# Third layer of a fused convolution block: t's squares in PSUM, three output pieces summed with x3 on TensorE, six stores

## The chip, the cores and the metric

The kernel runs on one core of one Trainium2 chip. The metric is the device time of one execution in microseconds, as the median of several runs. A profiled execution gives a trace with a span (first to last instruction) and its own time.

## The reference

One image x of 256 channels by 32x32 goes through four layers. Only the last is touched:

```
t, p, g = Wt @ x, Wp @ x, Wg @ x            # 128 channels each, x is here the third layer's output (x3)
att_k   = sum(alpha_k p^k g), k = 0, 1, 2   # over channels and pixels
y       = sum_k att_k alpha_k t^k           # quadratic in t, elementwise
z       = Wz @ y                            # 256 channels
out     = (z - mean(z)) * rsqrt(var(z) + 1e-5) * gn_w + gn_b + x     # mean, var over all of z
```

## The kernel before

Five instruction streams are written out by hand and joined by semaphores; each engine runs its own in order. C = 256 channels are two blocks (m = 0, 1) of 128 partitions; the 1024 pixels are two halves (hs) of 512 or four quarters (qs) of 256. x3 is kept as a sum x3_h + x3_l (high and low part) for the fp32r products.

The last stage, by stream:
- **TensorE (L1195 to L1256).** `layer3(h, q, n)` makes half h of projection q (g, p, t) in three products n (w_h x_h, w_l x_h, w_h x_l), each of two matmuls, into the banks L3_BANKS. For the second half g and p alternate, so that both end late. `att_sum(h)` adds the attention sums across partitions into ATT_BANK; the second call (L1236) comes after all of t's second half. Six warming matmuls follow (WARM_Z3), then gram products U = (Wz Wz^T) y by quarter (L1249), from which the variance is taken without z itself; then the sums (L1252, L1255) and eight z3 pieces (L1242).
- **ScalarE (L574 to L608).** Copies g (with a row sum), copies t to t3 and squares it to t3q in SBUF, makes two of four quarters of lin = cf1 t + cf0, makes xg = x3 + gb (gb = gn_b + layer 2's shift) in two instructions of 1024 columns, subtracts the mean from z3 in PSUM (L601, L608) and scales two pieces into zn (L606).
- **VectorE (L848 to L919).** Products p g and p p g with row sums (L851, L854), cf from ATT_BANK (L860), two quarters of lin (L867), y3 = cf2 t3q + lin (L875), the products of y3 with U (L883), gn_st (L898), mean and variance (L901 to L904), gn_s (L910), gn_b (L919), and six of eight output pieces z3 * gn_s + xg (L916).
- **GpSimd (L425 to L438).** The powers bn_rs and gn_rs, gb, and the last two output pieces (L438).
- **SyncE (L320 to L337).** Loads first; then six stores, each waiting for its pieces: four of 128 KB, two of 256 KB.

## Time and profile before

| | |
|---|---|
| median of 3 runs | 91.47 us (91.29 to 91.89) |
| profiled execution, its own time | 91.52 us |
| its span | 89.5 us |
| TensorE matmul busy | 83.0 us (93%) |
| VectorE, ScalarE, GpSimd busy | 66.4, 51.8, 31.7 us |
| mean granted TensorE clock | 0.991 of full |

PE is the matmul side of TensorE and PEld its weight loads, DVE is VectorE, ACT ScalarE, POOL GpSimd, SP SyncE; a q behind a name is the engine's instruction queue. L12 is line 12 of the kernel. "<-" after an idle time names what ended it. Matmuls are pipelined, so a group of n lasts n - 1 steps and one whole duration. The names are those of the memory: ex holds t3 and lin, rb t3q, y holds y3, z_h and z_l are x3_h and x3_l, v is x3, x_sb holds g3 and later xg, z holds p's products and later the output.

### The profile page before, as it was taken

The numbers are of one execution on the slowest core, as the hardware profiler recorded it, in microseconds if no ns is written. First come the engines' busy times: TensorE is split into PE (matmuls) and PEld (weight loads), VectorE is DVE, ScalarE is ACT, GpSimd is POOL, SyncE is SP. The second block draws the span as 40 slices with busy tenths as digits, with TensorE's granted clock in tenths as the row PEclk, the third lists the DMA queues.
The fourth block names the chain that finished last, engine by engine and source line by source line (L and its number), as shares of the span: only waits on it lengthen the run. The fifth ranks groups of instructions, "written<-read, shape, count | busy, mean of one in ns | idle before, by whom it ended". The sixth has DMA issues, their size and how long they took to land.

```text
span 89.5 us, 1347 instructions
## 1 busy us (share of the span) xinstructions
PE 83.0 (93%) x454; PEld 63.2 (71%) x454; DVE 66.4 (74%) x155; ACT 51.8 (58%) x97; POOL 31.7 (35%) x47
## 2 busy tenths in 40 slices
...
GB/s 44 313 396 329 0 0 0 0 0 0 0 4 7 0 0 0 0 0 0 7 4 0 0 0 0 0 0 7 0 0 0 0 0 0 0 0 0 17 280 171
DMA packets 2277, 3.54 MB, mean 40 GB/s; under 512 B 224, under 2 KB 1760, under 8 KB 2272
## 3 DMA queue, kind: packets, MB, share of 16 engines
...
q10 hardware_dynamic: 144, 0.16, 0.6%
q8 instruction: 3, 0.05, 0.2%
...
## 4 chain that ended last, share of the span: by engine, by line
PE 86%; DVE 6%; ACT 2%; issue 1%; POOL 1%; ACTq 0%; DVEq 0%
PE ps L1122 13%; PE ps L1203 10%; PE ps L1089 8%; PE ps L1104 8%; PE ps L928 7%; PE ps L947 6%; PE ps L1081 4%; PE ps L990 3%; PE ps L991 3%; PE ps L996 3%; PE ps L1249 2%; PE ps L936 2%; PE ps L980 2%; PE ps L1038 2%; DVE bn_st L793 2%; PE ps L969 2%
## 5 line engine op out<-in xcount | busy, mean ns | idle before, releaser
L744 DVE TENSOR_REDUCE nmx<-ps 128x1 f32<-128x1024 f32 x8 | 9.8, 1221 | 5.3 <-PE ps L1089 5.2
L522 ACT CAST et_h<-ps 128x512 fp32r<-128x512 f32 x16 | 8.6, 589 | 3.5 <-PE ps L1104 2.9
L628 DVE TENSOR_TENSOR et_l<-ps,et_h 128x512 fp32r<-128x512 f32 x16 | 10.2, 680 | 0.4 <-ACT et_h L522 0.4
L928 PE MATMUL ps<-const-bfloat16-1.0 128*128 128x512 bf16 x26 | 8.8, 484 | 0.8 <-PEq L1300 0.8
L516 ACT ACTIVATE ex<-ps,nmx 128x1024 f32<-128x1024 f32 x8 | 9.1, 1133 | 0.0
L1104 PE MATMUL ps<-ident,ex 128*128 128x128 f32 x64 | 8.4, 274 | 0.0
L1104 PEld LDWEIGHTS ps<-ident,ex 128*128 128x128 f32 x64 | 7.3, 141 | 1.0 <-issue 0.2
L421 POOL TENSOR_TENSOR v<-x_sb,z 128x512 f32<-128x512 f32 x4 | 5.2, 1304 | 5.1 <-ACT x_sb L528 5.0
L1081 PE MATMUL ps<-p_h,t_h 128*128 128x512 f32 x16 | 6.6, 414 | 0.0
L1089 PE MATMUL ps<-p_h,t_l 128*128 128x512 f32 x16 | 6.4, 400 | 0.0
L1089 PE MATMUL ps<-p_l,t_h 128*128 128x512 f32 x16 | 6.3, 395 | 0.0
L928 PEld LDWEIGHTS ps<-const-bfloat16-1.0 128*128 128x128 bf16 x26 | 3.0, 119 | 4.5 <-issue 3.6
L413 POOL TENSOR_SCALAR ex<-ex,rinv 128x1024 f32<-128x1024 f32 x4 | 4.5, 1129 | 3.5 <-DVE rinv L764 3.5
L433 POOL TENSOR_TENSOR gn_rs<-gn_ve,mhalf 128x1 f32<-128x1 f32 x1 | 0.5, 547 | 14.5 <-DVE gn_ve L904 14.5
L1122 PE MATMUL ps<-et_l,g_h 128*128 128x256 f32 x32 | 5.1, 286 | 0.0
L990 PE MATMUL ps<-z_h,w_h 128*128 128x512 f32 x12 | 5.1, 425 | 0.0
L991 PE MATMUL ps<-z_h,w_l 128*128 128x512 f32 x12 | 4.7, 392 | 0.0
L1203 PE MATMUL ps<-z_h,w_h 128*128 128x256 f32 (+1 forms) x16 | 4.3, 348 | 0.4 <-ACT z_h L568 0.4
L1122 PE MATMUL ps<-et_h,g_h 128*128 128x256 f32 x32 | 4.6, 284 | 0.0
L427 POOL TENSOR_TENSOR bn_rs<-bn_ve,mhalf 128x1 f32<-128x1 f32 x2 | 1.1, 554 | 9.7 <-DVE bn_ve L806 9.7
L1122 PEld LDWEIGHTS ps<-et_l,g_h 128*128 128x128 f32 x32 | 4.4, 189 | 0.1
L1122 PE MATMUL ps<-et_h,g_l 128*128 128x256 f32 x32 | 4.5, 282 | 0.0
...
## 6 DMA issues: line engine op xcount, KB each, us to landing
...
pb<-in_pack_b SPq DMA_DIRECT2D x1, 164.0 KB, 4.9
pa<-in_pack_a ACTq DMA_DIRECT2D x1, 152.0 KB, 4.2
...
```

Of the source, the lines that this page charges most:

```text
L516: nc.scalar.activation(ex[:, i % 2, :], pair(SCORE[i]), ACT.Exp, bias=nmx[:, i:i + 1], accum_out=rsum[:, i:i + 1]).then_inc(ex_done, 1)
L522: nc.scalar.copy(et_h[:, b * HT:(b + 1) * HT, ms(i)], bank(TRANS + b).rearrange("p (j n) -> p j n", j=HT)).then_inc(eth_ready, 1)
L628: return nc.vector.tensor_tensor(dst, src, as32(high), ALU.subtract)
L744: nc.vector.tensor_reduce(nmx[:, i:i + 1], pair(SCORE[i]), axis=AX.X, op=ALU.max, negate=True).then_inc(mx_done, 1)
L928: mm(bank(b), warm_w, warm_x, start=True, stop=True)
L990: mm(bank(b[h]), w2_h[:, k, cols], z_h[:, k, hs(h)], start=(k == 0), stop=False)
L991: mm(bank(b[h]), w2_l[:, k, cols], z_h[:, k, hs(h)], start=False, stop=False)
L1081: mm(b, t2_h[:, ms(i)], p2_h[:, hs(h)], start=True, stop=False)
L1089: j = mm(b, tpart[:, ms(i)], ppart[:, hs(h)], start=False, stop=(n == 1))
L1104: k = nc.tensor.transpose(ps[:, TRANS + b, ms(j)], ex[:, i % 2, ms(b * HT + j)], ident[:, :])
L1122: i = mm(ps[:, WSUM[q], qs(q % 2)], gpart[:, j, :], epart[:, j, qs(q)], start=(s == 0), stop=(s == W_PRODUCTS - 1), skip_group_check=True)
L1203: i = mm(ps[:, L3_BANKS[h][q], c.start - h * HALF:c.stop - h * HALF], w[:, k, (GCOL, PCOL, TCOL)[q]], xp[:, k, c], start=(n == 0 and k == ...
```

## The change

All of it lies in the last stage, but for the load of wz3t, which grows from 128 to 256 KB by a row of gn_w.
- TensorE finishes g's second half (all three products) ahead of p's. The second `att_sum` stands before the third product of t's second half. Warming matmuls there go from six to two. Then x3_h and x3_l of three output pieces (OUT_ACT) are laid into banks ("lanes") by identity matmuls; at the end y3 is multiplied onto them with the weights wz3s. The other five pieces (OUT_DVE) use wz3g, the weights times gn_w sqrt(C N).
- t's squares go to PSUM banks (T3Q); t's second half is copied by one quarter alone, and the last lin quarter reads PSUM. lin's third quarter is made on GpSimd.
- xg is made on GpSimd, for the five pieces only. GpSimd also makes the identity in fp32r, wz3g (early) and wz3s = wz3g * gn_rs (late), and adds no output piece.
- gn_sums and the matmul with gn_eps go; the epsilon becomes a fifth column of yu_sum. gn_wm = gn_w * gn_nm * sqrt(C N) takes the place of gn_s.
- ScalarE adds the mean's term to three groups in PSUM and brings the three lanes to SBUF with gn_b; it issues the sixth store. SyncE issues five.

```diff
-WARM_START, WARM_CONV1, WARM_GRAM, WARM_BN, WARM_Z3 = 11, 1, 3, 5, 6
+WARM_START, WARM_CONV1, WARM_GRAM, WARM_BN, WARM_Z3 = 11, 1, 3, 5, 2
...
-        t3q, y3 = rb, y2
+        y3 = y2
...
-        zn = o_sb = z
-        xg = x_sb
+        o_sb = z
+        xg = (x_sb[:, 0, :], rb)
...
         L3_BANKS = ((0, 1, 2), (3, 6, 7))
-        ATT_BANK, Z3, GAVG_BANK = 5, 0, 5
-        GRAM_BANK, U = 0, (5, 6, 7, 4)
-        WARM_BANK = (5, 1, 3)
+        ATT_BANK, GAVG_BANK = 5, 5
+        T3Q, GRAM_BANK, U = (4, 3), 0, (5, 2, 4, 7)
+        WARM_BANK = (5, 1, 1)
...
-        STORES = [(0, qs(0)), (0, qs(1)), (1, qs(0)), (1, qs(1)), (0, hs(1)), (1, hs(1))]
-        OUT_DVE, OUT_POOL = ([(m, c) for m, c, adder in OUT_PIECES if adder == a] for a in ("dve", "pool"))
-        Z3_EARLY, Z3_BEFORE_SUMS = 1, 3
+        OUT_DVE = [(0, qs(0)), (0, qs(1)), (1, qs(0)), (1, qs(1)), (0, qs(2))]
+        OUT_ACT = [(0, qs(3)), (1, qs(2)), (1, qs(3))]
+        Z3_BANK = ((3, 0), (3, 256), (2, 0), (2, 256), (4, 0))
+        LANE_BANK = (1, 6, 0)
+        def z3_at(n):
+            b, c = Z3_BANK[n]
+            return ps[:, b, c:c + HALF // 2]
+        def lane_at(n):
+            return ps[:, LANE_BANK[n], 0:HALF // 2]
...
+            sp.wait_ge(o_dve, 1)
+            sp.dma_start(out[ms(0), qs(0)], o_sb[:, 0, qs(0)]).then_inc(out_done, 16)
+            sp.wait_ge(o_dve, 2)
+            sp.dma_start(out[ms(0), qs(1)], o_sb[:, 0, qs(1)]).then_inc(out_done, 16)
+            sp.wait_ge(o_dve, 3)
+            sp.dma_start(out[ms(1), qs(0)], o_sb[:, 1, qs(0)]).then_inc(out_done, 16)
+            sp.wait_ge(o_dve, 4)
+            sp.dma_start(out[ms(1), qs(1)], o_sb[:, 1, qs(1)]).then_inc(out_done, 16)
+            sp.wait_ge(o_dve, 5)
+            sp.wait_ge(o_act, 1)
+            sp.dma_start(out[ms(0), hs(1)], o_sb[:, 0, hs(1)]).then_inc(out_done, 16)
+            sp.wait_ge(out_done, 6 * 16)
...
+            pool.wait_ge(id_ready, 1)
+            nc.gpsimd.tensor_scalar(ident_r[:, :], ident[:, :], 1.0, 0.0, ALU.mult, ALU.add).then_inc(identr_ready, 1)
+            pool.wait_ge(wz3_in, 16)
+            nc.gpsimd.tensor_scalar(gnw_row[:, :], gnw_rep, math.sqrt(C * N), 0.0, ALU.mult, ALU.add).then_inc(gnw_ready, 1)
+            pool.wait_ge(gnw_ready, 1)
+            nc.gpsimd.tensor_tensor(wz3g[:, :], wz3_sb, gnw_row[:, :], ALU.mult).then_inc(wz3g_ready, 1)
...
+            pool.wait_ge(gb_done, 1)
+            pool.wait_ge(x3l_ready, 2 * KT)
+            for m, cols in ((0, slice(0, 3 * HALF // 2)), (1, hs(0))):
+                nc.gpsimd.tensor_scalar(xg[m][:, cols], x3[:, m, cols], 1.0, gb[:, m:m + 1], ALU.mult, ALU.add).then_inc(xg_ready, 1)
+            pool.wait_ge(t3_ready, 2)
+            pool.wait_ge(cf_done, 1)
+            nc.gpsimd.tensor_scalar(lin[:, qs(2)], t3[:, qs(2)], cf[:, 1:2], cf[:, 0:1], ALU.mult, ALU.add).then_inc(lin_pool, 1)
             pool.wait_ge(gnve_done, 1)
             nc.gpsimd.tensor_tensor(gn_rs[:, :], gn_ve[:, :], mhalf[:, 0:1], ALU.pow).then_inc(gnrs_done, 1)
-            pool.wait_ge(xg_ready, KT)
-            for n, (m, c) in enumerate(OUT_POOL):
-                pool.wait_ge(zn_done, n + 1)
-                nc.gpsimd.tensor_tensor(o_sb[:, m, c], zn[:, m, c], xg[:, m, c], ALU.add).then_inc(o_pool, 1)
+            pool.wait_ge(gnrs_done, 1)
+            pool.wait_ge(wz3g_ready, 1)
+            nc.gpsimd.tensor_scalar(wz3s[:, :], wz3g[:, :], gn_rs[:, 0:1], 0.0, ALU.mult, ALU.add).then_inc(wz3s_ready, 1)
...
+            tb = L3_BANKS[0][2]
+            act.wait_ge(t3_done, 1)
+            nc.scalar.copy(t3[:, hs(0)], bank(tb)).then_inc(t3_ready, 1)
+            nc.scalar.activation(bank(T3Q[0]), bank(tb), ACT.Square).then_inc(t3q_ready, 1)
+            tb = L3_BANKS[1][2]
+            act.wait_ge(t3_done, 2)
+            nc.scalar.copy(t3[:, qs(2)], ps[:, tb, qs(0)]).then_inc(t3_ready, 1)
+            act.wait_ge(cf_done, 1)
+            act.wait_ge(t3_ready, 1)
+            nc.scalar.activation(lin[:, qs(1)], t3[:, qs(1)], ACT.Identity, scale=cf[:, 1:2], bias=cf[:, 0:1]).then_inc(lin_act, 1)
+            nc.scalar.activation(bank(T3Q[1]), bank(tb), ACT.Square).then_inc(t3q_ready, 1)
+            nc.scalar.activation(lin[:, qs(3)], ps[:, tb, qs(1)], ACT.Identity, scale=cf[:, 1:2], bias=cf[:, 0:1]).then_inc(lin_act, 1)
+            act.wait_ge(wz3sum_ready, 1)
+            act.wait_ge(y3_ready, len(Y3_PIECES))
+            nc.scalar.activation(y_scaled[:, :], y_sum[:, :], ACT.Identity, scale=wz3_sum[:, 0:1],
+                                 accum_out=gn_st[:, 0:1]).then_inc(gnst_done, 1)
+            act.wait_ge(gnwm_done, 1)
+            act.wait_ge(z3_done, 2)
+            nc.scalar.activation(bank(3), bank(3), ACT.Identity, bias=gn_wm[:, 0:1]).then_inc(zc_done, 1)
+            act.wait_ge(z3_done, 4)
+            nc.scalar.activation(bank(2), bank(2), ACT.Identity, bias=gn_wm[:, 1:2]).then_inc(zc_done, 1)
+            act.wait_ge(z3_done, 5)
+            nc.scalar.activation(z3_at(4), z3_at(4), ACT.Identity, bias=gn_wm[:, 0:1]).then_inc(zc_done, 1)
             act.wait_ge(gnb_done, 1)
...
+            for n, (m, c) in enumerate(OUT_ACT):
+                act.wait_ge(lane_done, n + 1)
+                nc.scalar.activation(o_sb[:, m, c], lane_at(n), ACT.Identity, bias=gn_b[:, m:m + 1]).then_inc(o_act, 1)
+            act.wait_ge(o_act, len(OUT_ACT))
+            act.dma_start(out[ms(1), hs(1)], o_sb[:, 1, hs(1)]).then_inc(out_done, 16)
...
-            dve.wait_ge(t3q_ready, 1)
             dve.wait_ge(attsum_done, 1)
             nc.vector.tensor_tensor(cf[:, :], ps[:, ATT_BANK, 0:3], a2c[:, :], ALU.mult).then_inc(cf_done, 1)
-            def lin_piece(n):
-                if n > 0:
-                    dve.wait_ge(t3_ready, n // 2 + 1)
-                    dve.wait_ge(t3q_ready, n // 2 + 1)
-                dve.wait_ge(cf_done, 1)
-                nc.vector.tensor_scalar(lin[:, Y3_PIECES[n]], t3[:, Y3_PIECES[n]], cf[:, 1:2], cf[:, 0:1], ALU.mult, ALU.add).then_inc(lin_dve, 1)
-            def y3_piece(n):
+            dve.wait_ge(cf_done, 1)
+            nc.vector.tensor_scalar(lin[:, qs(0)], t3[:, qs(0)], cf[:, 1:2], cf[:, 0:1], ALU.mult, ALU.add).then_inc(lin_dve, 1)
...
+            def y3_piece(n, lin_ready, count):
                 c = Y3_PIECES[n]
-                if n % 2 == 0:
-                    dve.wait_ge(lin_dve, n // 2 + 1)
-                else:
-                    dve.wait_ge(lin_act, n // 2 + 1)
-                nc.vector.scalar_tensor_tensor(out=y3[:, c], in0=t3q[:, c], scalar=cf[:, 2:3], in1=lin[:, c],
+                dve.wait_ge(lin_ready, count)
+                dve.wait_ge(t3q_ready, n // 2 + 1)
+                nc.vector.scalar_tensor_tensor(out=y3[:, c], in0=ps[:, T3Q[n // 2], qs(n % 2)], scalar=cf[:, 2:3], in1=lin[:, c],
                                                op0=ALU.mult, op1=ALU.add, accum_out=y_sum[:, n:n + 1]).then_inc(y3_ready, 1)
...
-            lin_piece(0)
-            y3_piece(0)
-            y3_piece(1)
-            lin_piece(2)
-            y3_piece(2)
-            y3_piece(3)
+            y3_piece(0, lin_dve, 1)
+            y3_piece(1, lin_act, 1)
+            y3_piece(2, lin_pool, 1)
+            y3_piece(3, lin_act, 2)
...
-            nc.vector.tensor_copy(gn_sums[:, :], ps[:, GAVG_BANK, 0:2]).then_inc(gnsum_done, 1)
-            dve.wait_ge(gnsum_done, 2)
-            nc.vector.scalar_tensor_tensor(out=gn_ve[:, :], in0=gn_sums[:, 0:1], scalar=gn_nm[:, 0:1], in1=gn_sums[:, 1:2],
+            dve.wait_ge(gnsum_done, 1)
+            nc.vector.scalar_tensor_tensor(out=gn_ve[:, :], in0=gn_nm[:, :], scalar=ps[:, GAVG_BANK, 0:1], in1=ps[:, GAVG_BANK, 1:2],
                                            op0=ALU.mult, op1=ALU.add).then_inc(gnve_done, 1)
-            dve.wait_ge(xg_ready, KT)
-            dve.wait_ge(zc_done, 1)
+            nc.vector.tensor_scalar(gn_wm[:, :], gnw, gn_nm[:, 0:1], math.sqrt(C * N), ALU.mult, ALU.mult).then_inc(gnwm_done, 1)
             dve.wait_ge(gnrs_done, 1)
-            nc.vector.tensor_scalar(gn_s[:, :], gnw, gn_rs[:, 0:1], math.sqrt(C * N), ALU.mult, ALU.mult).then_inc(gns_done, 1)
-            dve.wait_ge(gns_done, 1)
+            dve.wait_ge(gnwm_done, 1)
+            nc.vector.scalar_tensor_tensor(out=gn_b[:, :], in0=gn_wm[:, :], scalar=gn_rs[:, 0:1], in1=gnb,
+                                           op0=ALU.mult, op1=ALU.add).then_inc(gnb_done, 1)
             for n, (m, c) in enumerate(OUT_DVE):
-                if n > 0:
-                    dve.wait_ge(zc_done, 1 + m + KT * (c.start // HALF))
-                nc.vector.scalar_tensor_tensor(out=o_sb[:, m, c], in0=z3_at(m, c), scalar=gn_s[:, m:m + 1], in1=xg[:, m, c],
+                dve.wait_ge(xg_ready, m + 1)
+                dve.wait_ge(zc_done, 1 + n // 2)
+                nc.vector.scalar_tensor_tensor(out=o_sb[:, m, c], in0=z3_at(n), scalar=gn_rs[:, 0:1], in1=xg[m][:, c],
                                                op0=ALU.mult, op1=ALU.add).then_inc(o_dve, 1)
-                if n == 0:
-                    nc.vector.tensor_scalar(gn_b[:, :], gn_s[:, :], gn_nm[:, 0:1], None, ALU.mult).then_inc(gnb_done, 1)
...
                 for n in range(2):
-                    for q in (GQ, PQ):
-                        layer3(1, q, n, (k,))
-            for q in (GQ, PQ):
-                layer3(1, q, 2)
+                    layer3(1, GQ, n, (k,))
+            layer3(1, GQ, 2)
+            for n in range(3):
+                layer3(1, PQ, n)
             layer3(0, TQ, 2)
...
-            for n in range(3):
-                layer3(1, TQ, n)
-                if n == 1:
-                    att_sum(0)
+            layer3(1, TQ, 0)
+            att_sum(0)
+            layer3(1, TQ, 1)
             att_sum(1).then_inc(attsum_done, 1)
+            layer3(1, TQ, 2)
...
+            def residual(n):
+                m, c = OUT_ACT[n]
+                mm(lane_at(n), ident_r[:, :], x3_h[:, m, c], start=True, stop=False)
+                mm(lane_at(n), ident_r[:, :], x3_l[:, m, c], start=False, stop=False)
+            pe.wait_ge(identr_ready, 1)
             keep_warm(WARM_Z3, WARM_BANK[2])
-            def z3_pieces(first, last):
-                for m, c in Z3_PIECES[first:last]:
-                    pe.wait_ge(y3_ready, 1 + Y3_PIECES.index(c))
-                    mm(z3_at(m, c), wz3_sb[:, ms(m)], y3[:, c], start=True, stop=True, skip_group_check=True).then_inc(z3_done, 1)
+            for n in range(len(OUT_ACT)):
+                residual(n)
             for n, c in enumerate(Y3_PIECES):
-                if n == 2:
-                    z3_pieces(0, Z3_EARLY)
                 pe.wait_ge(y3_ready, n + 1)
                 mm(ps[:, U[n], 0:c.stop - c.start], gram[:, :], y3[:, c], start=True, stop=True).then_inc(u_done, 1)
+            def z3_piece(n):
+                m, c = OUT_DVE[n]
+                mm(z3_at(n), wz3g[:, ms(m)], y3[:, c], start=True, stop=True, skip_group_check=True).then_inc(z3_done, 1)
             pe.wait_ge(yu_done, 1)
-            mm(ps[:, GAVG_BANK, 0:2], ones_w[:, :], gn_eps[:, :], start=True, stop=False)
-            z3_pieces(Z3_EARLY, Z3_BEFORE_SUMS)
+            pe.wait_ge(wz3g_ready, 1)
+            z3_piece(0)
             pe.wait_ge(gnst_done, 2)
-            mm(ps[:, GAVG_BANK, 0:2], ones_w[:, :], gn_st[:, :], start=False, stop=True).then_inc(gnavg_done, 1)
-            z3_pieces(Z3_BEFORE_SUMS, len(Z3_PIECES))
+            mm(ps[:, GAVG_BANK, 0:2], ones_w[:, :], gn_st[:, :], start=True, stop=True).then_inc(gnavg_done, 1)
+            z3_piece(1)
+            pe.wait_ge(yu_done, 3)
+            z3_piece(2)
+            z3_piece(3)
+            z3_piece(4)
+            pe.wait_ge(wz3s_ready, 1)
+            for n, (m, c) in enumerate(OUT_ACT):
+                mm(lane_at(n), wz3s[:, ms(m)], y3[:, c], start=False, stop=True).then_inc(lane_done, 1)
```

## Rows read from the trace of the kernel before

**Rows 1.** Chain of waits in time order, from 60 us: start, length, work
```profile
67.87 8.17 PE ps L1203 x42
...
82.58 0.56 POOL gn_rs L433
...
84.23 0.56 ACT z L606
...
85.98 0.48 DVE z L916
```

**Rows 2.** Busy time by stretch: length, PE, PEld, DVE, ACT, POOL, clock, DMA
```profile
83.00:86.50 3.50, 1.25 (x6) 0.76 (x4) 2.89 (x8) 2.17 (x5) 1.57 (x3) 1.00 0.36 120
```

**Rows 3.** Timeline from layer 3 to cf: start, length, engine, line, operation, idle before
```profile
72.25 0.62 PE L1203 MATMUL ps<-z_l,w_h 128*128 128x512 f32 x2
...
73.61 1.52 PE L1203 MATMUL ps<-z_l,w_h 128*128 128x512 f32 x6
...
74.26 0.60 ACT L576 ACTIVATE x_sb<-ps 128x512 f32<-128x512 f32 x1 [0.90 <-PE ps L1203]
...
74.98 0.69 DVE L851 SCALAR_TENSOR_TENSOR z<-ps,x_sb 128x512 f32<-128x512 f32 x1 [0.15 <-ACT x_sb L576]
...
76.53 0.30 PEld L1230 LDWEIGHTS ps<-att,ones_w 128*128 128x128 f32 x2 [0.23 <-issue]
...
76.77 0.59 ACT L579 COPY ex<-ps 128x512 f32<-128x512 f32 x1 [0.52 <-PE ps L1203]
...
77.05 0.16 DVE L860 TENSOR_TENSOR cf<-ps,a2c 128x3 f32<-128x3 f32 x1 [0.64 <-PE ps L1230]
```

**Rows 4.** The same timeline, from cf to the sums
```profile
77.45 0.60 ACT L571 ACTIVATE ex<-ex,cf 128x256 f32<-128x256 f32 x1
...
77.96 0.57 ACT L585 ACTIVATE rb<-ps 128x512 f32<-128x512 f32 x1
...
79.48 0.48 DVE L875 SCALAR_TENSOR_TENSOR y<-rb,cf,ex 128x256 f32<-128x256 f32 x1
...
81.38 0.16 DVE L898 TENSOR_REDUCE gn_st<-yu_sum 128x1 f32<-128x4 f32 x1
```

**Rows 5.** The same timeline, from the sums to the last store
```profile
81.84 2.40 PE L1242 MATMUL ps<-y,wz_sb 128*128 128x256 f32 x10
...
82.02 0.16 DVE L901 TENSOR_SCALAR gn_nm<-ps 128x1 f32<-128x1 f32 x1 [0.48 <-PE ps L1255]
...
82.21 1.24 ACT L601 ACTIVATE ps<-ps,gn_nm 128x512 f32<-128x512 f32 x2 [0.72 <-DVE gn_nm L901]
...
83.26 0.23 DVE L910 TENSOR_SCALAR gn_s<-pb,gn_rs 128x2 f32<-128x2 f32 x1 [0.76 <-POOL gn_rs L433]
...
84.69 0.44 ACT L608 ACTIVATE ps<-ps,gn_nm 128x256 f32<-128x256 f32 x1
...
86.54 0.33 SPq L336 DMA_DIRECT2D out<-z  x1
```

**Rows 6.** Timelines of VectorE and of GpSimd about 10 us
```profile
9.39 0.55 DVE L622 TENSOR_TENSOR w2bd_h<-w2c_h,bm8s 128x384 fp32r<-128x384 f32 x1
...
9.67 0.77 POOL L378 TENSOR_SCALAR et_h<-et_h 64x510 fp32r<-64x510 f32 x1 [2.37 <-DVE et_h L665]
...
9.86 0.98 DVE L622 TENSOR_TENSOR w2bd_l<-w2c_l,bm8s 128x384 fp32r<-128x384 f32 x1
```

**Rows 7.** Page and groups by line: instructions | busy, mean ns | idle before
```profile
L413 POOL TENSOR_SCALAR ex<-ex,rinv 128x1024 f32<-128x1024 f32 x4 | 4.5, 1129 | 3.5 <-DVE rinv L764 3.5
...
L427 POOL TENSOR_TENSOR bn_rs<-bn_ve,mhalf 128x1 f32<-128x1 f32 x2 | 1.1, 554 | 9.7 <-DVE bn_ve L806 9.7
...
L438 POOL TENSOR_TENSOR z<-z,x_sb 128x256 f32<-128x256 f32 x2 | 1.4, 723 | 1.8 <-ACT z L606 1.8
```

**Rows 8.** DMA issues: size, median us from issue to landing
```profile
pb<-in_pack_b SPq DMA_DIRECT2D x1, 164.0 KB, 4.9
...
pa<-in_pack_a ACTq DMA_DIRECT2D x1, 152.0 KB, 4.2
```

More of the change, by code:

```diff
@@ L173, in build @@
         cf = sb("cf", [P, 3])
+        ident_r = sb("ident_r", [P, P], f32r)
+        gnw_row = sb("gnw_row", [P, C])
+        wz3g = sb("wz3g", [P, C])
+        wz3s = sb("wz3s", [P, C])
+        gn_wm = sb("gn_wm", [P, KT])
         wz3c = sb("wz3c", [P, KT, PR])
@@ L313, in build @@
         GAIN_TILES = {2: 0, 3: 2, 4: 3}
-        N_CONST = 6 + ORDER + 1
+        N_CONST = 5 + ORDER + 1
         block = ctx.enter_context(nc.Block())
@@ L326, in _ @@
             sp.dma_start(w3t_sb[:, :, :], w3t.rearrange("(k p) m -> p k m", p=P)).then_inc(w3t_in, 16)
[L327 to L337 removed]
+            sp.dma_start(wz3_in_sb[:, :], wz3t).then_inc(wz3_in, 16)
+            sp.wait_ge(o_dve, 1)
[10 more added lines that the diff above has]
+            sp.wait_ge(out_done, 6 * 16)
         @block.gpsimd
@@ L568, in _ @@
                 nc.scalar.activation(x3_h[:, m, c], x3[:, m, c], ACT.Identity, bias=bn_b[:, m:m + 1]).then_inc(x3h_ready, 1)
-            def lin_piece(n):
-                c = Y3_PIECES[n]
-                nc.scalar.activation(lin[:, c], t3[:, c], ACT.Identity, scale=cf[:, 1:2], bias=cf[:, 0:1]).then_inc(lin_act, 1)
             for h, (gbk, _, _) in enumerate(L3_BANKS):
@@ L586, in _ @@
-            lin_piece(3)
-            act.wait_ge(gb_done, 1)
-            for m in range(KT):
-                nc.scalar.activation(xg[:, m, :], x3[:, m, :], ACT.Identity, bias=gb[:, m:m + 1]).then_inc(xg_ready, 1)
-                if m == 0:
-                    act.wait_ge(wz3sum_ready, 1)
-                    act.wait_ge(y3_ready, len(Y3_PIECES))
-                    nc.scalar.activation(y_scaled[:, :], y_sum[:, :], ACT.Identity, scale=wz3_sum[:, 0:1],
-                                         accum_out=gn_st[:, 0:1]).then_inc(gnst_done, 1)
```

57 lines of the change are left out of this document (11 added, 46 removed).

## The prediction

> **What bounds the kernel now.** I read the chain of waits in order of time first. It says what ends last: TensorE carries it up to the normalization, then single short instructions of VectorE, GpSimd and ScalarE follow one another to the last addition at 85.98 [rows 1]. Busy TensorE is no bound after that: from 83.00 to 86.50 it worked 1.25 us of 3.50, at a granted clock of 1.00 [rows 2]. The change touches nothing on the chain before 70.9 us, so I then read the timeline in three stretches, from the third layer's projections to cf [rows 3], from cf to the sums [rows 4], and from the sums to the last store [rows 5]. In the first the reader is to see that ScalarE sits idle 0.90 us for g's second half; in the second, that y3's last quarter starts only at 79.48; in the third, that 4.5 us lie between gn_nm (82.02) and the issue of the last store (86.54). What follows that issue, 89.50 - 86.54 = 2.96 us, is landing and end, which the change leaves alone.
>
> **Projections and cf.** Rows of two and of six full-width matmuls (0.62 and 1.52 us) give 0.225 us per matmul and 0.39 from the start of the last to its end [rows 3]. The third-layer matmuls are the same in number; g's second half ends at the tenth from 70.9 us instead of the fourteenth, so 4 x 0.225 = 0.9 us sooner, and ScalarE copies it at 73.35 instead of 74.26. But the product of p and g needs p's second half too, whose last matmul stays sixteenth: 73.61 + 3 x 0.225 + 0.39 = 74.68. The product starts at 74.72, not 74.98: 0.26 gained of 0.9. g's first half comes two matmuls sooner, so VectorE is through with its pair of products by then. From this product to cf it was 77.05 - 74.98 = 2.07 us, all of it unchanged work: cf at 76.79.
>
> The wait for that sum now stands in TensorE's queue ahead of the third product of t's second half. TensorE arrives there about 76.03 and waits until 76.53 - 0.26 = 76.27; behind it are queued that product, the warming matmuls, the residual ones and the gram products. Who pays is ScalarE: the sum's pair takes 0.25 to 0.30, the two matmuls end at 76.52 + 0.225 + 0.39 = 77.14, and t3's copy starts at 77.17 instead of 76.77, 0.40 late. It copies a quarter where it copied a half. A half takes 0.59 [rows 3]; 256 columns less are worth about 0.21 (one 512-column step in place lasts some 0.66, being half of 1.24 plus the overlap, a 256-column one 0.44 [rows 5]): 0.38. And the next instruction no longer waits for this copy, so it can overlap it by 0.1. lin's second quarter therefore starts at 77.45, as before. Bounds: 0.1 sooner, 0.2 later.
>
> **From cf to the sums.** With lin at 77.45 the rest of ScalarE's queue also keeps its old times: the square at 77.96 (0.57 into SBUF; into PSUM I take the same, the in-place rows reaching 0.66), y3's second quarter on its heels [rows 4]. What goes is VectorE's own lin of the third quarter (0.41), now on GpSimd. GpSimd's price: 1.13 for 1024 columns with a scale pointer [rows 7], so 0.29 if all of it scales with the columns; 256 columns with two inputs took 0.72 [rows 7], the upper end. 0.43 taken, nearer to the first as it is the same form. It is ready near 78.05, before the square is (78.59, with 0.06 to pass the news on), so it hides. The last lin reads t straight from PSUM, starts at 78.44 and ends at 79.0; y3's fourth quarter starts at 79.06 instead of 79.48: 0.42 gained. From there to the reduction is 81.38 - 79.48 = 1.90, the same four products with U. Reduction at 80.96.
>
> **From the sums to the last store.** gn_nm follows by 0.64: 81.60. The copy gn_sums is gone, worth 0.06: from gn_nm to gn_rs it was 82.58 - 82.02 = 0.56, now 0.50. gn_rs starts at 82.10, and VectorE goes on 0.68 later (83.26 - 82.58): gn_b at 82.78. TensorE's first matmul after the sums follows the reduction by 81.84 - 81.38 = 0.46: 81.42. Ten instructions lasted 2.40, so 0.225 each and 0.45 for one 256-column product of two instructions [rows 5]. Four z3 products and three lanes: lanes start at 83.22, 83.67 and 84.12, and the last ends at 84.12 + 0.225 + 0.38 = 84.73. Their weights wz3s come from GpSimd: 82.10 + 0.56, then 0.08 and 0.43 = 83.17, so just in time; at 0.72 the lanes slip by 0.3. ScalarE centres bank 3 from 82.2 (after gn_wm) to 82.86, bank 2 from 82.96 to 83.62, the quarter in bank 4 to 83.98; then three lanes, each between 0.44 (bias pointer, in place) [rows 5] and 0.56 (scale and bias pointers, to SBUF) [rows 1]. 0.45 taken, being nearer in form: ends 84.35, 84.76, 85.21. Its own store issues 0.08 later, as SyncE's did after VectorE (85.98 + 0.48 to 86.54): 85.29. Nothing is queued behind that store. VectorE's five additions at 0.41 apart from 82.90, the third waiting for bank 2, end at 84.97, store at 85.05.
>
> One conflict is not free. gn_b (two SBUF inputs) and wz3s both start on gn_rs. An early instruction of VectorE with two SBUF inputs took 0.98 while GpSimd was at work, where its equal took 0.55 when it began ahead of GpSimd [rows 6]: it looks as if it had waited for the other's end. If gn_b waits for wz3s, the additions start at 83.3, all five run back to back and end at 85.43, store at 85.51; if wz3s waits for gn_b, the lanes slip by 0.28 and ScalarE's store is at 85.57. Without the conflict it is 85.29. I take 85.5. The Trainium skill says it more sharply (SBUF — State Buffer, Who interferes with whom): a VectorE instruction with two SBUF inputs and a GpSimd one that reads SBUF exclude each other, and whichever is first holds the port to its end. By that rule the store is at 85.5, without it at 85.3; the 0.98 against 0.55 agrees with it [rows 6].
>
> **What hides.** GpSimd's ident_r, gnw_row and wz3g fall in its 9.4 us of idle time ahead of bn_rs [rows 7]; xg (768 and 512 columns, about 1.5 us at 1.13 per 1024) falls between 72.9 and 74.5, three microseconds before its next instruction. TensorE's six residual matmuls (about 0.12 each) take the place of four warming ones. The 128 KB that wz3t grows by is last in SyncE's first loads, used tens of microseconds later. If GpSimd's cover at 72.9 went, lin's third quarter would come late, which counts only beyond 0.5 us.
>
> **Sum.** Last issue 85.5 instead of 86.54: -1.04, made of -0.42 to the reduction, -0.06 in gn_nm's chain and -0.56 after it. Against the execution's own 91.52 us (span 89.50 and 2.02 around it) 90.5; the median of runs, 91.47, lies 0.05 lower. Store bounds: the last two, 256 KB each, come closer together than before, and one is issued by ScalarE. Its only other transfer landed after 4.2 us (152 KB), SyncE's nearest in size after 4.9 (164 KB) [rows 8], so I take nothing, with 0.3 to 0.5 as the upper end.
>
> **Rivals.**
> - *The first gain doesn't come.* t's second half is 0.40 late by design, and everything up to y3 rests on ScalarE's queue making it up. If the quarter copy doesn't overlap, and squares into PSUM last 0.66, y3's fourth quarter starts 0.2 to 0.4 later: 90.7 to 90.9. For it: ScalarE has no idle time left from 77.17 to 79.0. Against: each step has its row.
> - *The last stage becomes bound by weights or landing.* wz3s at 0.72 (+0.3), or ScalarE's store landing 0.4 late: 90.8 to 91.3. For it: the lanes wait on GpSimd with no slack. Against: 1.13 for four times the columns.
> - *No conflict, and TensorE's pace holds:* 90.1 to 90.3.
> - *Slower: the granted clock falls.* Four warming matmuls go, and TensorE waits 0.24 at the sum and about 0.6 before the averages. If it then ran at the 1.2 GHz level, the seven products after the sums would take 0.90 each: +3.15 - 1.04, so 93.6. It decides from 2.3 products on (1.04 / 0.45). Against: the clock stayed at 1.00 with TensorE at work for 1.25 of 3.50 us [rows 2].
>
> **Chances.** Forecast (90.3 to 90.7) 0.42; first gain missing 0.20; weights or landing 0.14; no conflict 0.12; clock, or another loss of over 1 us, 0.12. A measurement of this kernel can tell about 1% (0.9 us) from no change, so faster by more needs a gain of over 0.91: no conflict (0.12) and some eight tenths of the forecast (0.34), 0.46. Within 1%: the rest of the forecast and the two rivals that eat a part, 0.42; slower: 0.12. The range 90.0 to 91.6 leaves out the slow case and the best of the gains; the forecast's own is 90.3 to 90.7.
>
> **What would show it.** Relative to the changed kernel's own start: g's second copy near 73.35, the product at 74.7, cf at 76.8, t3's copy near 77.2 (later than before), y3's fourth quarter at 79.1, the reduction at 81.0, lanes from 83.2, the last store about 85.5 from ScalarE. A gn_b of 0.5 or more, or wz3s delayed by as much, shows the conflict. I am wrong if y3's fourth quarter is not sooner than 79.4, if lanes begin after 83.6, or if the granted clock falls below 1.00 before 84.

## The result and the profile after

| | before | after |
|---|---|---|
| median | 91.47 us (91.29 to 91.89, 11 runs) | 90.58 us (90.46 to 91.17, 11 runs) |
| profiled execution, its own time | 91.52 us | 90.49 us |
| its span | 89.5 us | 88.7 us |
| ScalarE, VectorE, GpSimd busy | 51.8, 66.4, 31.7 us | 49.4, 65.6, 34.6 us |
| mean granted TensorE clock | 0.991 | 1.00 |

The ratio is 0.9907 (95% interval 0.9887 to 0.9927): 0.9% faster, just inside the 1% that I counted as no change, and 0.08 us from the forecast. Two profiled executions can't be compared at the same clock reading, since the third layer's projections begin at 67.87 us in the one [rows 1] and 67.67 in the other, and the kernels of the experiments below begin them between 67.58 and 68.03, although TensorE's work ahead of them is the same in all. (GpSimd's three new instructions at 55.9 to 57.8 us and the longer load of wz3t are no reason for it: `front_only`, which has neither, is the one at 67.58.) So S is the start of those projections from here on, and times are given behind S.

The timeline of the changed kernel, from g's second half to cf (columns as in [rows 3]):

```profile
72.69 0.19 PEld L1206 LDWEIGHTS ps<-z_l,w_h 128*128 128x128 f32 x1 [0.23 <-DVE z_l L848]
...
73.23 0.60 ACT L593 ACTIVATE x_sb<-ps 128x512 f32<-128x512 f32 x1 [0.53 <-PE ps L1206]
...
74.68 0.69 DVE L867 SCALAR_TENSOR_TENSOR z<-ps,x_sb 128x512 f32<-128x512 f32 x1 [0.52 <-PE ps L1206]
...
76.23 0.30 PEld L1233 LDWEIGHTS ps<-att,ones_w 128*128 128x128 f32 x2 [0.49 <-issue]
...
76.48 0.71 PE L1206 MATMUL ps<-z_l,w_h 128*128 128x512 f32 x2
76.75 0.16 DVE L875 TENSOR_TENSOR cf<-ps,a2c 128x3 f32<-128x3 f32 x1 [0.64 <-PE ps L1233]
...
77.22 0.37 ACT L600 COPY ex<-ps 128x256 f32<-128x256 f32 x1 [1.08 <-PE ps L1206]
...
77.49 0.60 ACT L603 ACTIVATE ex<-ex,cf 128x256 f32<-128x256 f32 x1
...
79.10 0.48 DVE L884 SCALAR_TENSOR_TENSOR y<-ps,cf,ex 128x256 f32<-128x256 f32 x1
...
81.00 0.16 DVE L905 TENSOR_REDUCE gn_st<-yu_sum 128x1 f32<-128x5 f32 x1
```

g's copy comes 5.56 us behind S instead of 6.39, so 0.83 sooner, as the diff says. But TensorE now waits 0.23 us (first line) for the low part of x3's last piece, which VectorE writes until 72.63. And it stands 0.49 us ahead of the second attention sum; ScalarE, which had waited 0.52 us for t's second half [rows 3], waits 1.08.

The same timeline, from the averages to the last two stores:

```profile
82.13 0.55 POOL L456 TENSOR_TENSOR gn_rs<-gn_ve,mhalf 128x1 f32<-128x1 f32 x1 [3.87 <-DVE gn_ve L910]
...
82.71 0.22 DVE L916 SCALAR_TENSOR_TENSOR gn_b<-gn_wm,gn_rs,pb 128x2 f32<-128x2 f32 x1 [0.53 <-POOL gn_rs L456]
82.79 0.50 POOL L459 TENSOR_SCALAR wz3s<-wz3g,gn_rs 128x256 f32<-128x256 f32 x1
...
83.34 1.56 PE L1270 MATMUL ps<-y,wz3s 128*128 128x256 f32 x6
...
84.14 1.28 ACT L622 ACTIVATE z<-ps,gn_b 128x256 f32<-128x256 f32 x3
...
85.43 0.38 SPq L344 DMA_DIRECT2D out<-z  x1
85.45 0.37 ACTq L624 DMA_DIRECT2D out<-z  x1
```

gn_b and wz3s run side by side. The two last stores are issued 0.02 us apart, and the page gives both a longer way to landing than the 2.2 us that the two of 256 KB took before:

```profile
out<-z SPq DMA_DIRECT2D x4, 128.0 KB, 2.0
...
out<-z SPq DMA_DIRECT2D x1, 256.0 KB, 2.6
out<-z ACTq DMA_DIRECT2D x1, 256.0 KB, 2.8
```

From both traces, us (the spans to two digits, 89.50 and 88.68):

| | before | after | difference |
|---|---|---|---|
| S | 67.87 | 67.67 | -0.20 |
| S to the reduction (L898, L905) | 13.51 | 13.33 | -0.18 |
| reduction to gn_rs | 1.20 | 1.13 | -0.07 |
| gn_rs to the last issue | 3.96 | 3.32 | -0.64 |
| last issue to the span's end | 2.96 | 3.23 | +0.27 |
| own time beyond the span | 2.02 | 1.81 | -0.21 |
| sum | 91.52 | 90.49 | -1.03 |

The first line is the scatter of S. What the change did up to the last issue is -0.89 us; of this 0.27 is given back behind it. The sixth line recurs: time beyond the span is 1.78 to 1.87 us in all 11 executions of the changed kernel and 1.95 to 2.07 in all 51 of the kernel before that ran beside the experiments (spans here to a tenth). So some 0.2 us of the measured gain lie outside the span, where no step of the change was meant to act; what makes them isn't shown.

### The profile page after: what moved, and what is told of

Read it like the earlier page. It is cut to its first block, busy times and chain, and to the rows that moved or that the text cites. A ratio compares the mean times of both kernels' runs of the same rounds, so it can differ in the third digit from the quotient of the medians.

```text
span 88.7 us, 1355 instructions
## 1 busy us (share of the span) xinstructions
PE 82.8 (93%) x454; PEld 63.0 (71%) x454; DVE 65.6 (74%) x152; ACT 49.4 (56%) x95; POOL 34.6 (39%) x51
## 4 chain that ended last, share of the span: by engine, by line
PE 78%; DVE 7%; DMA 5%; ACT 4%; issue 2%; DVEq 0%; ACTq 0%
PE ps L1125 13%; PE ps L1206 10%; PE ps L1092 9%; PE ps L1107 8%; PE ps L950 6%; DMA pa<-in_pack_a 5%; PE ps L1084 4%; PE ps L993 3%; PE ps L994 3%; PE ps L999 3%; PE ps L983 2%; PE ps L939 2%; PE ps L1041 2%; DVE bn_st L809 2%; PE ps L972 2%
## 5 line engine op out<-in xcount | busy, mean ns | idle before, releaser
L931 PE MATMUL ps<-const-bfloat16-1.0 128*128 128x512 bf16 x22 | 7.4, 479 | 0.8 <-PEq L1315 0.8
L931 PEld LDWEIGHTS ps<-const-bfloat16-1.0 128*128 128x128 bf16 x22 | 2.4, 117 | 4.3 <-issue 3.8
L1206 PE MATMUL ps<-z_h,w_l 128*128 128x256 f32 (+1 forms) x16 | 4.3, 343 | 0.0
L1125 PEld LDWEIGHTS ps<-et_h,g_h 128*128 128x128 f32 x32 | 4.2, 189 | 0.1
```

Of the source, the lines that this page charges most:

```text
L931: mm(bank(b), warm_w, warm_x, start=True, stop=True)
L1125: i = mm(ps[:, WSUM[q], qs(q % 2)], gpart[:, j, :], epart[:, j, qs(q)], start=(s == 0), stop=(s == W_PRODUCTS - 1), skip_group_check=True)
L1206: i = mm(ps[:, L3_BANKS[h][q], c.start - h * HALF:c.stop - h * HALF], w[:, k, (GCOL, PCOL, TCOL)[q]], xp[:, k, c], start=(n == 0 and k == ...
```

## The experiments

All ratios compare with the kernel before on the same chip, where its median was 91.39 to 91.47 us. "Last issue" is that of the last store behind S, "end" the way from there to the span's end, both of the profiled execution.

| kernel | last issue | end | median | ratio (95% interval) |
|---|---|---|---|---|
| before | 18.67 | 2.96 | 91.47 | |
| after | 17.78 | 3.23 | 90.58 | 0.991 (0.989 to 0.993) |
| front_only | 18.79 | 3.09 | 91.73 | 1.003 (1.001 to 1.005) |
| tail_only | 17.83 | 3.20 | 90.82 | 0.993 (0.990 to 0.996) |
| alternate | 17.87 | 3.22 | 90.64 | 0.992 (0.988 to 0.995) |
| warm0 | 17.79 | 3.23 | 90.59 | 0.992 (0.989 to 0.996) |
| lin_dve | 18.08 | 3.24 | 91.11 | 0.996 (0.993 to 0.9995) |
| square_sbuf | 17.77 | 3.22 | 90.59 | 0.991 (0.988 to 0.995) |
| sum_last | 17.45 | 3.23 | 90.34 | 0.988 (0.985 to 0.991) |
| four_stores | 17.77 | 3.07 | 90.46 | 0.989 (0.986 to 0.992) |
| fifth_free | 17.76 | 3.21 | 90.54 | 0.990 (0.988 to 0.992) |
| sum_last_fifth | 17.46 | 3.20 | 90.17 | 0.986 (0.983 to 0.988) |
| best_a | 17.47 | 3.05 | 90.03 | 0.984 (0.982 to 0.987) |
| split_scale | 17.35 | 3.17 | 90.18 | 0.986 (0.983 to 0.989) |

**One part alone.** front_only is the kernel before with the new order of TensorE, two warming matmuls, the quarter copy, the squares in PSUM and lin on GpSimd; the tail stays.

> The kernel before with the first part of the change alone: g's second half first, the second sum ahead of t's third product, squares in PSUM, t's quarter copy, lin's third quarter on GpSimd; everything from the sums on (and xg on ScalarE) as before. Own theory: the reduction comes 0.2 us sooner than before, so 91.2 to 91.35, and the other 0.65 us of the gain belong to the part after the sums. Rivals: all of the gain is made here, 90.6 to 90.8; or none is, 91.4 to 91.6.

It missed: 91.73 us, no gain, and 0.3% slower than before. y3's fourth quarter starts 11.43 us behind S, exactly as in the changed kernel, and the reduction 13.51, exactly as before. Its timeline, where y3's last quarter becomes the sums:

```profile
79.01 0.48 DVE L870 SCALAR_TENSOR_TENSOR y<-ps,cf,ex 128x256 f32<-128x256 f32 x1
79.13 0.59 PE L1235 MATMUL ps<-y,wz_sb 128*128 128x256 f32 x2
...
79.56 1.03 PE L1242 MATMUL ps<-y,gram 128*128 128x256 f32 x4
...
80.19 0.42 DVE L878 SCALAR_TENSOR_TENSOR z<-ps,y 128x256 f32<-128x256 f32 x1
...
80.63 0.42 DVE L878 SCALAR_TENSOR_TENSOR z<-ps,y 128x256 f32<-128x256 f32 x1
...
81.09 0.16 DVE L891 TENSOR_REDUCE gn_st<-yu_sum 128x1 f32<-128x4 f32 x1
```

Before's tail has one z3 product (L1235 here) in TensorE's queue between the second and third gram product. It filled a wait for y3; now y3 is sooner, the wait is gone, and the z3 product itself stands in front of the last two gram products. VectorE's products with them come 0.43 and 0.44 apart instead of 0.34. The changed kernel puts that z3 product behind all four (80.20). So the first gain needs a move that I had counted nowhere. Behind the reduction the next two z3 products, which also stand ahead of the matmul of the sums, start 0.13 us later than before (12.99 for 12.86 behind S), and the last issue is 0.12 later.

tail_only is the opposite, the changed kernel with the first part undone, but for one wait (below):

```diff
-                    layer3(1, GQ, n, (k,))
-            layer3(1, GQ, 2)
-            for n in range(3):
-                layer3(1, PQ, n)
+                    for q in (GQ, PQ):
+                        layer3(1, q, n, (k,))
+            for q in (GQ, PQ):
+                layer3(1, q, 2)
...
-            nc.scalar.copy(t3[:, qs(2)], ps[:, tb, qs(0)]).then_inc(t3_ready, 1)
+            nc.scalar.copy(t3[:, hs(1)], bank(tb)).then_inc(t3_ready, 1)
```

The second sum goes behind t's third product, the squares to SBUF and lin's third quarter to VectorE as well.

> The changed kernel with its first part undone up to y3: g and p alternate, the second sum follows all of t, t is copied by halves and squared into SBUF, lin's third quarter is VectorE's. From the gram products on it is the changed kernel. Own theory: y3's fourth quarter comes as late as before (11.6 us after the start of the third layer, against 11.4 in the changed kernel), but the rest takes the changed kernel's way from there, so the last store is issued some 0.7 us sooner than before: 90.7 to 90.9. Rival: the two parts only gain together, 91.2 or more.

90.82 us, as expected: 0.7% of the 0.9% is the tail's, and 0.84 of the 0.89 us at the last issue. The last issue is 0.05 later than in the changed kernel. The median is 0.24 later, of which some 0.13 lie outside the span (1.94 us beyond it on the mean of its executions, 1.81 in the changed kernel). But y3's fourth quarter was to come as late as before, 11.6 us behind S, and came at 11.48:

```profile
77.82 0.58 ACT L601 ACTIVATE c<-ps 128x512 f32<-128x512 f32 x1
...
77.97 0.48 DVE L881 SCALAR_TENSOR_TENSOR y<-y,cf,ex 128x256 f32<-128x256 f32 x1
...
78.38 0.41 DVE L895 TENSOR_SCALAR ex<-ex,cf 128x256 f32<-128x256 f32 x1
```

The same two of VectorE in the kernel before, whose square ends at 78.53 [rows 4]:

```profile
78.11 0.48 DVE L875 SCALAR_TENSOR_TENSOR y<-rb,cf,ex 128x256 f32<-128x256 f32 x1
...
78.62 0.41 DVE L867 TENSOR_SCALAR ex<-ex,cf 128x256 f32<-128x256 f32 x1
```

There VectorE's lin of the third quarter waits for t's second square (`dve.wait_ge(t3q_ready, n // 2 + 1)` in `lin_piece`), though it doesn't read it. The changed kernel drops that wait, and tail_only doesn't put it back: lin starts 0.41 us behind y3's second quarter, ahead of the square's end, where before it was 0.51. So tail_only has 0.13 of the 0.18 us that the changed kernel gains at y3's fourth quarter, about 0.1 of it by the dropped wait; only 0.05 is left to all the moves of the first part together.

**The parts of the front, one by one.** In `alternate`, g and p take turns again (the first hunk above). In `square_sbuf` ScalarE writes t's squares to SBUF and y3 reads them there. In `lin_dve` lin's third quarter is VectorE's again. In `sum_last` one line moves:

```diff
-            att_sum(1).then_inc(attsum_done, 1)
             layer3(1, TQ, 2)
+            att_sum(1).then_inc(attsum_done, 1)
```

> The changed kernel with g and p of the second half alternating as before. Own theory: the product of p and g waits for p's last matmul in either order, and g first costs TensorE a wait of 0.2 us for x3's low part; so g first is worth at most 0.1 us, and the time is 90.5 to 90.7. Rival: g's early copy is worth a good part of the 0.9 us that it comes sooner: 91.0 or more.

> The changed kernel with t's squares in SBUF again, so that y3 reads two SBUF tensors while GpSimd makes lin's third quarter from SBUF. Theory of an exclusive port: GpSimd's lin (0.56 us in the changed kernel) or one of y3's first two quarters (0.48 each) shows as 0.7 or more, as it waits for the other; the time rises by 0.1 to 0.2 to 90.7. Rival: no such wait, both rows keep their lengths and the time stays at 90.5 to 90.65.

> The changed kernel with lin's third quarter given back to VectorE (0.41 us between y3's second and third quarter). Own theory: VectorE is then what y3's fourth quarter waits for; it starts about 0.3 us later (79.4 instead of 79.10), all of it reaches the end: 90.8 to 90.95. Rival: VectorE had time to spare while the squares were made: 90.5 to 90.65.

> The changed kernel with the second attention sum put back behind the third product of t's second half. Own theory: in the changed kernel TensorE waits 0.49 us for the last product of p and g and only then makes t's third product, so t3's quarter copy starts at 77.22, after cf (76.75 to 76.91), and lin's second quarter at 77.49 waits for that copy. With the sum last, t's second half is done about 0.5 us sooner (copy near 76.65), cf comes about 0.1 later (76.85), lin's second quarter starts near 77.1, y3's fourth quarter near 78.8 instead of 79.10, and the time falls by 0.2 to 0.3 to 90.3 to 90.4. Rival: cf is what y3 waits for and loses as much as the copy gains: 90.6 to 90.8.

`alternate` loses 0.09 us at the last issue and `square_sbuf` nothing: g first is worth a tenth at most, the squares' place no time. Nor does the port theory of `square_sbuf` show: GpSimd's lin took 0.62 us for 0.56, not 0.7, and y3's second quarter, begun while it ran, 0.49. `lin_dve` costs 0.30 us at y3's fourth quarter and at the last issue, as expected: y3's third quarter can't start until VectorE has made lin. Its median is 0.53 later; some 0.2 of this lie outside the span (2.02 us on the mean). `sum_last` beats the changed kernel, by 0.33 us at the last issue. Its timeline:

```profile
76.46 0.28 PE L1233 MATMUL ps<-att,ones_w 128*128 128x3 f32 x2
76.66 0.37 ACT L600 COPY ex<-ps 128x256 f32<-128x256 f32 x1 [0.54 <-PE ps L1206]
...
76.88 0.16 DVE L875 TENSOR_TENSOR cf<-ps,a2c 128x3 f32<-128x3 f32 x1 [0.78 <-PE ps L1233]
...
77.07 0.60 ACT L603 ACTIVATE ex<-ex,cf 128x256 f32<-128x256 f32 x1
...
78.74 0.48 DVE L884 SCALAR_TENSOR_TENSOR y<-ps,cf,ex 128x256 f32<-128x256 f32 x1
```

S is 67.64 here. Behind S, cf comes 0.16 later than in the changed kernel, the copy 0.53 sooner (9.02 for 9.55), lin 0.39 sooner, y3's fourth quarter 0.33 sooner. The sum ahead of t's last product bought 0.16 us for cf, which nothing on the way to y3's last quarter needed, and cost the copy 0.53, which everything in ScalarE's queue needed.

**The clock.** `warm0` has no warming matmul at all there (WARM_Z3 = 0 instead of 2).

> The changed kernel with none of the warming matmuls ahead of the residual ones (two there, six before the change). Own theory: TensorE's granted clock stays at 1.00 up to its last matmul, residual and gram products start when y3's quarters come, and the time stays at 90.5 to 90.7. Rival: the clock falls to the 1.2 GHz level in the last stage, and the seven products after the sums take 0.90 instead of 0.45 us each: 93 or more.

90.59 us, and the same rows. In the changed kernel the clock stays at its 2.4 GHz level with TensorE at work for 1.91 of 3.00 us, as the busy time by stretch shows (columns as in [rows 2]):

```profile
83.00:86.00 3.00, 1.91 (x9) 1.09 (x7) 2.07 (x5) 2.30 (x5) 0.29 (x1) 1.00 0.44 148
```

**Behind the last issue.** `four_stores` lets SyncE send the first four pieces as two stores of 256 KB instead of four of 128.

> The changed kernel with SyncE's four stores of 128 KB made two of 256 KB (four stores in all). Own theory: in the changed kernel SyncE's last store was issued 0.37 us after its data (85.06 to 85.43), because the issue of the one before ran until 85.32, and so it ran into ScalarE's at 85.45; both landed late (2.6 and 2.8 us against 2.2). With fewer issues SyncE's last store goes out near 85.1, ScalarE's lands after about 2.4, and the time falls by 0.2 to 0.4 to 90.2 to 90.4. Rival: what counts is the bytes that are still under way; stores held back until 83.9 make it no better: 90.6 to 90.8.

90.46 us, 0.12 below the changed kernel; I expected 0.2 to 0.4. The last issue is where it was (17.77), so the 0.16 us by which the trace is shorter lie behind it. SyncE's last store does go out sooner, 17.49 us behind S instead of 17.76, but ScalarE's still lands after 2.7 us, not the 2.4 of the theory.

**What sets the lanes.** In the trace of the changed kernel ScalarE runs from 82.23 to its store with hardly a gap. Was it the bound? `fifth_free` takes one of its steps away (0.44 us, the centring of VectorE's fifth piece); GpSimd adds the shift to x3 instead, behind wz3s. `sum_last_fifth` is this edit on top of `sum_last`, and `best_a` adds the four stores.

> The changed kernel, but ScalarE no longer centres the fifth piece that VectorE finishes (its copy into z3's place, 0.44 us in the profile of the changed kernel, is gone); GpSimd adds the shift gn_b to that piece's own share of x3 instead, in a new buffer, after wz3s. Theory (ScalarE, not TensorE or VectorE, sets the last part: its three eviction steps and three lanes follow each other without a gap): its lanes start when TensorE has the first lane product, about 0.2 us sooner, its store is issued about 0.2 us sooner, and the time is 90.3 to 90.45. Rival (the landing of the two last stores, or SyncE's own last store, sets the end): ScalarE's store is sooner, the end is not, 90.5 to 90.65. Rival (GpSimd's new instruction is late): VectorE's last addition waits for it and the time is 90.6 to 90.9.

> The same edit on top of the kernel in which the second att sum stands after t's third product (90.34 us). If ScalarE sets the last part and the two gains are in different places of the chain, they add: 90.1 to 90.2, with y3's fourth addition at 11.1 us behind the start of the third layer's matmuls and ScalarE's store about 0.2 us sooner behind it than in the kernel with the sum moved alone. If SyncE's queue sets the end, 90.25 to 90.4.

> The sum after t's third product, the fifth piece without ScalarE's centring, and four stores instead of six (two of 256 KB by SyncE for the first halves, then one of 128 KB; ScalarE's last of 256 KB unchanged). If all three gains lie in different places they add: 90.34 less 0.2 less 0.1, 90.0 to 90.1. If SyncE's queue was the bound for ScalarE's sooner end, this one is faster than the kernel with six stores by 0.1 to 0.2; if the landing of ScalarE's 256 KB sets the end, the two are alike within 0.05.

`fifth_free` shows no gain: 90.54. Its lanes in the timeline:

```profile
83.37 1.16 PEld L1278 LDWEIGHTS ps<-y,wz3s 128*128 128x128 f32 x6 [0.31 <-POOL wz3s L462]
83.38 1.56 PE L1278 MATMUL ps<-y,wz3s 128*128 128x256 f32 x6
...
84.17 1.28 ACT L626 ACTIVATE z<-ps,gn_b 128x256 f32<-128x256 f32 x3 [0.44 <-PE ps L1278]
```

With S at 67.72 the lanes start 16.45 us behind S, against 16.47. ScalarE is idle for the very 0.44 us it was spared, until TensorE's first lane product is there. So ScalarE's own chain only happened to end at the same time. My theory fell, and with it the rival whose time was met, as ScalarE's store is not sooner. What the lanes wait for is TensorE, and TensorE waits 0.31 us for wz3s. Accordingly `sum_last_fifth` has the last issue of `sum_last` (17.46 and 17.45); that its median is 0.17 lower isn't seen in the traces, and the intervals overlap. `best_a`, with the last issue where it was, is 0.18 us shorter behind it than `sum_last`, as `four_stores` is 0.16 shorter than the changed kernel. At 90.03 us it is the fastest kernel here, 1.6% below the kernel before.

The last run follows the lanes one step further back, to GpSimd's wz3s. On top of `best_a`:

```diff
-            nc.gpsimd.tensor_scalar(wz3s[:, :], wz3g[:, :], gn_rs[:, 0:1], 0.0, ALU.mult, ALU.add).then_inc(wz3s_ready, 1)
+            for m in range(KT):
+                nc.gpsimd.tensor_scalar(wz3s[:, ms(m)], wz3g[:, ms(m)], gn_rs[:, 0:1], 0.0, ALU.mult, ALU.add).then_inc(wz3s_ready, 1)
...
-            pe.wait_ge(wz3s_ready, 1)
             for n, (m, c) in enumerate(OUT_ACT):
+                pe.wait_ge(wz3s_ready, m + 1)
```

> The fastest kernel so far (90.03 us: sum last, no centring of the fifth piece, four stores) with one more edit: GpSimd scales the weights of ScalarE's three lanes in two instructions of 128 columns instead of one of 256, and TensorE's first lane waits for the first of them alone. Theory after the last runs (the lanes start when TensorE has wz3s: GpSimd's instruction of 0.50 us, then 0.05 us, then 0.80 us to ScalarE's first lane): an instruction of 128 columns is estimated at 0.25 to 0.35 us, from 0.50 us for 256 and 0.22 us for the smallest ones, so TensorE's first lane product and ScalarE's first lane start 0.15 to 0.25 us sooner behind GpSimd's square root than in that kernel (0.56 and 1.36 us behind its end there), ScalarE's store 0.1 to 0.2 us sooner, and the time is 89.85 to 89.95. Rival (SyncE's store of the last piece VectorE finishes, or the landing, sets the end by now): the lanes start sooner by as much, the time stays at 90.0. Rival (ScalarE's own chain of steps sets the lanes' start): the lanes' start does not move.

(The 0.56 and 1.36 us count from the start of wz3s in `best_a`, not from the square root's end.) The half instruction took 0.38 us, more than estimated, and the lanes followed: TensorE 0.48 and ScalarE 1.24 us behind the start of wz3s, the last issue 0.12 sooner. So wz3s does set the lanes. The time did not follow: 90.18, no faster than `best_a`, because the end grew by the same 0.12, from 3.05 to 3.17, as the rival with the landing had it. Why shows in the busy time by stretch, whose last two columns are the mean busy share of the 16 DMA engines and GB/s (a transfer counts in the stretch in which it starts, so a share can pass 1). The changed kernel:

```profile
85.50:86.00 0.50, 0.00 (x0) 0.00 (x0) 0.00 (x0) 0.00 (x0) 0.00 (x0) 1.00 0.80 266
86.00:86.50 0.50, 0.00 (x0) 0.00 (x0) 0.00 (x0) 0.00 (x0) 0.00 (x0) 1.00 0.84 279
86.50:87.00 0.50, 0.00 (x0) 0.00 (x0) 0.00 (x0) 0.00 (x0) 0.00 (x0) 1.00 1.01 389
```

`best_a`:

```profile
84.50:85.00 0.50, 0.12 (x1) 0.00 (x0) 0.28 (x1) 0.50 (x2) 0.00 (x0) 1.00 1.02 385
85.00:85.50 0.50, 0.00 (x0) 0.00 (x0) 0.00 (x0) 0.14 (x1) 0.00 (x0) 1.00 0.74 270
85.50:86.00 0.50, 0.00 (x0) 0.00 (x0) 0.00 (x0) 0.00 (x0) 0.00 (x0) 1.00 1.05 385
86.50:87.00 0.50, 0.00 (x0) 0.00 (x0) 0.00 (x0) 0.00 (x0) 0.00 (x0) 1.00 1.00 381
87.00:87.50 0.50, 0.00 (x0) 0.00 (x0) 0.00 (x0) 0.00 (x0) 0.00 (x0) 1.00 0.70 258
```

`split_scale`, its last stretch:

```profile
87.00:87.50 0.50, 0.00 (x0) 0.00 (x0) 0.00 (x0) 0.00 (x0) 0.00 (x0) 1.00 0.87 320
```

The DMA engines work to the end at full share, from 86.5 us on in the changed kernel and from 85.5 on in `best_a`, after a gap between its first two stores (0.74). By the DMA records of the traces the last row of the output has been moved 19.79 us behind S in `best_a` and 19.78 in `split_scale`: a store issued 0.12 us sooner only queues 0.12 us longer.

While the stores of 128 KB are under way, 264 to 279 GB/s are moved at a share of 0.79 to 0.85, with those of 256 KB 377 to 393 at full share. There are two things in this. SyncE issues the small stores of the changed kernel one right behind the other:

```profile
83.90 0.43 SPq L337 DMA_DIRECT2D out<-z  x1
84.38 0.45 SPq L339 DMA_DIRECT2D out<-z  x1
84.87 0.45 SPq L341 DMA_DIRECT2D out<-z  x1
```

128 KB every 0.49 us are 267 GB/s, so a fifth of the DMA engines' time passes without a store to work on. And at work they move some 333 GB/s (estimated from 266 at a share of 0.80) against 381 at 1.00. No run separates the two. The Trainium skill has both sides of it (Perfetto Trace Analysis, DMA Optimizations): larger transfers move at a better rate, and splitting lets some start sooner if the DMA engines are otherwise idle. Here the larger stores end sooner, by 0.16 and 0.18 us, although their first bytes move some 0.4 us later behind S. Not all of that is the rate: the last row has been moved only 0.08 us sooner in `four_stores` than in the changed kernel (20.10 for 20.18 behind S) and 0.04 sooner in `best_a` than in `sum_last` (19.79 for 19.82). The rest lies between the last row and the span's end, and its cause stays open.

## Why the prediction was right, and where it was not

The total was met, 90.5 for 90.58, and so were, inside the span, the place where most of the gain arises and the engine that issues last. Several terms were off, and partly against each other.

- **"0.42 gained" at y3's fourth quarter measured 0.18** (11.61 behind S before, 11.43 after). The step that failed is the sixteen matmuls in a row: the product of p and g should have started 6.85 us behind S and started at 7.01. I had carried 0.225 us per matmul through, and the new order meets the low part of x3's last piece too soon: with the 0.23 us wait of the timeline the sixteenth matmul starts 0.10 late, and the product another 0.06. A further 0.09 is the copy behind the sum. From there each step held: the copy starts 0.25 late, lin 0.24, y3 0.24, the reduction 0.24. And 0.13 of the 0.18 is to be had without these moves: `tail_only` has it with the old order, most of it by the dropped wait for the square, which is no step of the forecast.
- **The sum ahead of t's third product.** I priced its cost to ScalarE at 0.40 us and let the shorter copy win it back. It cost 0.65 (the copy starts 9.55 us behind S, before 8.90), and the shorter copy and its overlap with lin, 0.10 as forecast, won back 0.41 of this (lin 9.82, before 9.58). But what stood beside it was the better order: the quarter copy without the moved sum is worth 0.33 us more (`sum_last`). I compared with the kernel before and not with the same kernel without the step.
- **The rival "the first gain doesn't come"** was thus half true, by another way than its condition (squares took 0.59, not 0.66).
- **lin on GpSimd** took 0.56 instead of 0.43, and hid, as forecast: y3's third quarter waits for the square until about then. It is the part of the front that pays (`lin_dve`): behind the moved sum, y3's fourth quarter would otherwise start 11.73 us behind S, later than before.
- **The conflict of gn_b and wz3s was predicted, at 0.2 us, and did not come.** By the Trainium skill (SBUF — State Buffer, Who interferes with whom) the two exclude each other, and I had the store at 85.5 by that rule and at 85.3 without it. The rows disagree for this pair: gn_b lasts 0.22 us and wz3s, begun 0.08 us after it, 0.50, against 0.47 for the like instruction on xg that runs in `fifth_free` at 83.31. gn_b has two columns. With 256 columns `square_sbuf` shows no wait of more than 0.06 us either. Where VectorE's operands have 512 columns the rows agree with the rule, at 56.66 us of the changed kernel:

```profile
56.48 0.68 DVE L644 TENSOR_TENSOR t_l<-y,t_h 128x512 fp32r<-128x512 f32 x1
56.66 1.09 POOL L437 TENSOR_TENSOR wz3g<-wz_in_sb,gnw_row 128x256 f32<-128x256 f32 x1
```

  GpSimd's product of 256 columns takes 1.09 us beside it, and 0.72 in the kernel before, where VectorE reads one input from PSUM [rows 7]. No run changes this pair alone. There it is hidden.
- **What took the conflict's place:** the last issue came 3.32 us behind gn_rs, 3.40 forecast, 3.19 without the conflict. wz3s took 0.50 for 0.43, and from TensorE's first lane product to ScalarE's first lane it is 0.80 us, where I had 0.225 + 0.38 = 0.61. The lanes do wait for GpSimd, as the rival "bound by weights or landing" had it, but at 0.50 us and not at its 0.72.
- **The landing, "I take nothing",** cost: 0.6 us by the page (2.8 for 2.2), 0.27 up to the span's end. I had named 0.3 to 0.5 as the upper end, and not seen that the stores as a whole fill the DMA engines: the last issue is 0.89 us sooner, but the last row of the output has been moved only 0.36 sooner (20.18 us behind S for 20.54).
- **The clock rival is refuted:** in the changed kernel and in `warm0` the granted clock is 1.00 all through the third layer and the tail.

Set against the 1.04 us of the sum, 0.15 were missing up to the last issue and 0.27 behind it: behind S the change took 0.62 us off the span. That the profiled execution still came out at 90.49 is due to S, 0.20 sooner, and 0.21 less outside the span. The first is scatter. The second recurs in every execution of the changed kernel, but the forecast carried the time outside the span over as it was. So the size was met in part by luck: with 2.02 us outside the span the median would lie near 90.8, above the forecast's own range of 90.3 to 90.7.
